# A four-layer transformer kernel on eight cores: order of the first loads, copies in eight jobs, and nine extra products

**Trace summary.** One profiled execution on the slowest core, in us unless ns is written; L12 is line 12 of the kernel. 1 busy time (PEld: TensorE's weight loads), 2 busy tenths in 40 slices (PEclk: granted clock), 3 DMA queues, 4 the chain that ended last, 5 costly groups with the idle time before them and its releaser, 6 DMA issues. The chain is left out here.

```text
span 280.3 us, 5058 instructions; the slowest of 8 cores (274.1 to 280.3 us)
## 1 busy us (share of the span) xinstructions
PE 236.8 (84%) x1652; PEld 162.2 (58%) x1652; DVE 197.8 (71%) x592; ACT 161.9 (58%) x325; POOL 106.0 (38%) x124
## 2 busy tenths in 40 slices
PE   0753798969898898499999999999999999775986
PEld 0420564526545575367876767686766858454675
DVE  4305569899999797499997993778776976422451
ACT  2160399978756555255763664794878579531533
POOL 7104858999548469003407920500101003110220
PEclk9996599999999999999999999999999999957679
DMA  6990004956936969901930000000000000000001
GB/s 134 212 84 22 0 7 88 126 104 112 130 61 98 125 99 123 127 6 43 127 128 5 0 0 4 2 4 0 3 0 4 0 5 0 4 0 0 0 0 40
DMA packets 6633, 14.18 MB, mean 51 GB/s; under 512 B 1706, under 2 KB 2602, under 8 KB 6602
## 3 DMA queue, kind: packets, MB, share of 16 engines
q0 software_dynamic: 3344, 8.43, 22.4%
...
## 5 line engine op out<-in xcount | busy, mean ns | idle before, releaser
L796 ACT ACTIVATE probs<-shared 128x512 f32<-128x512 f32 (+1 forms) x160 | 77.4, 564 | 41.7 <-PE shared L588 21.1
L977 DVE CUSTOM_DVE_ANT_0 shared<-shared,future_strip 128x128 f32<-128x128 f32 (+3 forms) x128 | 61.0, 503 | 5.3 <-PE shared L542 4.9
L542 PE MATMUL shared<-k,q 121*128 121x512 f32 (+2 forms) x192 | 60.2, 398 | 1.5 <-DVE mx L977 1.2
L564 PE MATMUL shared<-q,k 123*128 123x256 f32 x320 | 56.6, 302 | 5.2 <-DMA q<-m_parts 4.9
L564 PEld LDWEIGHTS shared<-q,k 123*128 123x128 f32 x320 | 47.1, 191 | 12.5 <-DMA q<-m_parts 6.4
L980 DVE TENSOR_REDUCE mx<-shared 128x1 f32<-128x512 f32 x64 | 43.9, 687 | 6.4 <-PE shared L542 6.2
L542 PEld LDWEIGHTS shared<-k,q 121*128 121x128 f32 x192 | 32.3, 190 | 15.4 <-issue 7.0
L1137 POOL TENSOR_TENSOR rstd<-var_eps,half_neg 128x2 f32<-128x2 f32 (+1 forms) x10 | 8.4, 835 | 85.0 <-DVE var_eps L905 85.0
L588 PE MATMUL shared<-probs,v_all 128*32 128x256 f32 (+1 forms) x640 | 38.9, 363 | 0.6 <-ACT probs L796 0.3
L588 PEld LDWEIGHTS shared<-probs,v_all 128*32 128x32 f32 x640 | 16.8, 109 | 17.8 <-issue 5.6
L521 PE MATMUL shared<-rope,pick 128*96 128x512 f32 x64 | 19.9, 441 | 3.1 <-DVE mx L977 1.4
...
(10 more groups left out here) (154 smaller groups left out, 382.4 us busy)
## 6 DMA issues: line engine op xcount, KB each, us to landing
...
```

Source lines behind the costliest of these rows:

```text
L542: give(nc.tensor.matmul(ps[:, 0:wide], q_stack[i // HB][0:FLAG_ROW + 1, HG * g + h, i % HB * P:(i % HB + 1) * P], k_stack[kh][0:FLAG_ROW + ...
L564: ins = nc.tensor.matmul(ps[:, hh * Q:(hh + 1) * Q], k_stack[j // HB][0:NROW, h, j % HB * P:(j % HB + 1) * P], q_stack[c * Q // H][0:NROW, ...
L796: freed(nc.scalar.activation(dst, src, ACT.Exp, scale=SCALE), "step", n)
L977: ins = nc.vector.tensor_tensor_reduce(ps, ps, future_strip[:, H - width:H], 1.0, NEVER, ALU.add, ALU.max, accum_out=dst)
```

**Old kernel.**

| | us |
|---|---|
| median of three runs | 282.79 |
| the profiled execution | 282.36 |
| its span, slowest core | 280.3 |
| spans of the eight cores | 274.1 to 280.3 |
| TensorE busy | 236.8 (84%) |
| VectorE busy | 197.8 (71%) |
| ScalarE busy | 161.9 (58%) |
| GpSimd busy | 106.0 (38%) |

**Computes.**

```python
x = L0_attn_a_x                                   # (4, 1024, 128), float32
x = x + attn_a(layernorm(x), ...)                 # latent attention with rope, 16 heads, causal
x = x + ffn(layernorm(x), W1, b1, W2, b2)         # ternary weights, gelu
x = x + attn_b(layernorm(x), ...)                 # recurrence over time, gated
x = x + ffn(layernorm(x), W1, b1, W2, b2)

# attn_a
kv_c = x @ W_kv
kv_c = kv_c * rsqrt(mean(kv_c * kv_c) + EPS) * g_kv
q_c = x @ W_q
k_content, v, q_content = heads(kv_c @ W_kdec), heads(kv_c @ W_vdec), heads(q_c @ W_qdec)
k_rope, q_rope = apply_rope(heads(x @ W_krope)), apply_rope(heads(q_c @ W_qrope))
q, k = concat([q_content, q_rope]), concat([k_content, k_rope])
attn = softmax(where(causal, q @ k.T * scale, -inf))
return (attn @ v) @ W_o
```

**Change tried.** The second half of x is loaded right behind the first, and ahead of both table halves. The load of `pick` waits for the rope weights, and the loads of the flag and mask rows of the stacks wait for the second table half; GpSimd does them in its list, behind its first `kv_mean` and behind its first `rotate`. The 24 content copies become eight jobs of three copies, each of which waits only for the content product that it reads. The lists of TensorE, ScalarE, VectorE, GpSimd and SyncE, and the banks of all products, are new: among other things, `rotate:0` to `rotate:2` stand ahead of `ln_apply:pro1` on VectorE (`ln:pro1` is still ahead of them), and both `content` products stand ahead of the first `restack`. Nine products of the tile `ones` with itself (`warm`, 128 x 128, float32), whose result nobody reads, stand in TensorE's list: one behind `piece:1`, seven in the last chain of small stages, one at the very end.

```diff
 def place_products():
...
-        if bank is not None:
+        if job[0] == "warm":
+            where[job] = (bank, had[bank] + 1, given[bank])
+        elif bank is not None:
...
+            def warm(n):
+
+                if n == 0:
+                    pe.wait_ge(pool_set, 1)
+                ps = take("warm", n)
+                nc.tensor.matmul(ps[:, 0:P], ones[:], ones[:], start=True, stop=True)
...
-            def flag_rows():
-                pool.dma_start(pick, head_picks.bitcast(F32R)).then_inc(picks_in, 16)
+            def rows():
+                pool.wait_ge(table_in[1], 16)
                 for half in range(2):
                     pool.dma_start(k_stack[half][FLAG_ROW:NROW, :, :], k_rows[:, half].bitcast(F32R)).then_inc(rows_in, 16)
                     row = q_stack[half][FLAG_ROW:FLAG_ROW + 1, :, :]
                     pool.dma_start(row, q_row[:, half].bitcast(F32R)).then_inc(rows_in, 16)
+
+            def picks():
+                pool.wait_ge(early_rope_in, 16)
+                pool.dma_start(pick, head_picks.bitcast(F32R)).then_inc(picks_in, 16)
...
-            def content_fill():
-
-                for x_ in range(2):
-                    read(sp, "content", 0, x_)
-                for g in GROUPS:
-                    for x_ in range(2):
-                        for rows, part in content_rows(0, g, x_):
-                            sp.dma_start(rows, part).then_inc(cont_in[g], 16)
+            def content_fill(g, x_):
+
+                read(sp, "content", 0, x_)
+                for rows, part in content_rows(0, g, x_):
+                    sp.dma_start(rows, part).then_inc(cont_in[g], 16)
...
             for k in range(2):
-                if k == 1:
-                    sp.wait_ge(early_rope_in, 16)
                 sp.dma_start(xs[:, k * HB:(k + 1) * HB, :], x[:, k * HB:(k + 1) * HB, :]).then_inc(x_in[k], 16)
-                cols = slice(k * H, (k + 1) * H)
-                sp.dma_start(table[:, :, cols], rope_table[:, :, cols]).then_inc(table_in[k], 16)
+            sp.dma_start(table[:, :, 0:H], rope_table[:, :, 0:H]).then_inc(table_in[0], 16)
+            sp.wait_ge(early_rope_in, 16)
+            sp.dma_start(table[:, :, H:T], rope_table[:, :, H:T]).then_inc(table_in[1], 16)
```

The heads of the new lists, and the end of TensorE's:

```diff
 DVE_TABLE
-ln:pro0 ln_apply:pro0 kv_mean:0 kv_scale:0 ln:pro1 rotate:0 ln_apply:pro1 rotate:1 low:0 rotate:2 stacked:0:3 low:1 rotate:3 content_low:0:1
+ln:pro0 ln_apply:pro0 kv_mean:0 kv_scale:0 ln:pro1 rotate:0 rotate:1 rotate:2 ln_apply:pro1 low:0 content_low:0:1 content_low:0:0 low:1 rotate:3
 POOL_TABLE
-flag_rows ln:pro0 kv_mean:0 ln:pro1 rotate:0 rotate:1 rotate:2 rotate:3 rotate:8 kv_mean:1 rotate:4 fill:8 rotate:5 rotate:9 rotate:6 rotate:10
+ln:pro0 kv_mean:0 picks ln:pro1 rotate:0 rows rotate:1 rotate:2 rotate:3 rotate:8 rotate:4 kv_mean:1 rotate:5 fill:8 rotate:9 rotate:6 rotate:10
 SP_TABLE
-content_fill split:0 split:1 split:2 split:3 split:4 split:5 split:6 split:7 split:8 split:9 ternary_load late_load split:10 split:11 split:12
+content_fill:0:0 content_fill:1:0 content_fill:2:0 content_fill:2:1 content_fill:3:0 content_fill:3:1 content_fill:0:1 content_fill:1:1 split:0
 PE_TABLE
+step:159@6 rwkv_out:1@5 values:75 values:76 values:77 values:78 values:79 warm:1@2 out:15@5 heads:3@7 ffn_bias:2:1@5 project:3@4 warm:2@1 warm:3@3
+warm:4@3 turn:ffn2_1@1 turn:ffn1_2@2 warm:5@0 warm:6@6 hidden:2:1:0@6 hidden:2:1:1@1 hidden:2:1:2@3 hidden:2:1:3@4 ffn_out:2:1 hidden:1:2:0@7
+turn:rwkv_2@4 rk:2@3 rv:2@1 hidden:1:2:1@3 hidden:1:2:2@0 rr:2@1 ffn_bias:1:2@1 warm:7@4 hidden:1:2:3@4 rwkv_out:2@5 ffn_out:1:2 turn:ffn2_2@2
+ffn_bias:2:2@3 hidden:2:2:0@1 hidden:2:2:1@6 hidden:2:2:2@0 hidden:2:2:3@7 ffn_out:2:2 warm:8@3
```

More of the change, by code:

```diff
@@ L89 @@
 PE_TABLE = """
[L90 to L133, removed]
@@ L134 @@
-hidden:2:2:2@0 hidden:2:2:3@6 ffn_out:2:2
+turn:pro0@7 kv:0@4 qT:0@2 raw:0@0 raw:1@6 raw:2@7 kvT:0@5 raw:3@2 content:0:1@4 content:0:0@3 restack:0:0@4 turn:pro1@0 restack:0:1@5 restack:0:2@3
+restack:0:3@1 raw:8@0 v:0@7 restack:1:0@6 kv:1@1 raw:4@0 restack:1:1@5 restack:1:2@4 restack:1:3@3 restack:2:0@7 raw:5@6 restack:2:1@2 restack:2:2@4
+raw:9@3 restack:2:3@1 raw:6@0 restack:3:0@7 restack:3:1@5 restack:3:2@4 restack:3:3@2 piece:0@5 piece:1@7 warm:0@6 piece:2@4 piece:3@6 raw:10@1
+kvT:1@2 restack:4:0@5 restack:4:1@3 raw:7@4 piece:4@5 piece:5@0 qT:1@6 piece:6@5 piece:7@7 restack:4:2@2 restack:4:3@3 v:1@6 piece:8@5 maximum:0@2
@@ new lines @@
+piece:9@1 piece:10@3 raw:11@0 piece:11@7 piece:12@1 piece:13@2 piece:14@3 piece:15@7 restack:5:0@6 restack:5:1@2 restack:5:2@1 maximum:1@4 raw:12@5
+piece:16@6 raw:13@0 restack:5:3@3 restack:6:0@4 restack:6:1@2 piece:17@7 restack:6:2@1 restack:6:3@4 piece:18@3 piece:19@2 piece:20@6 piece:21@1
+restack:7:0@7 piece:22@3 piece:23@2 restack:7:1@6 restack:7:2@1 restack:7:3@3 maximum:2@7 step:0@5 step:1@6 step:2@1 piece:24@3 piece:25@5 piece:26@2
+piece:27@6 piece:28@4 piece:29@7 step:3@3 content:1:1@2 piece:30@5 piece:31@1 piece:32@7 piece:33@4 piece:34@5 piece:35@3 raw:14@1 values:0@0 values:1
@@ new lines @@
+piece:36@7 step:4@5 piece:37@4 piece:38@6 piece:39@0 maximum:3@7 step:5@3 step:6@4 step:7@6 step:8@5 content:1:0@0 maximum:4@7 piece:40@3 raw:15@4
+piece:41@6 out:0@1 piece:42@7 step:9@5 step:10@3 values:2@6 values:3 values:4@5 piece:43@2 step:11@7 step:12@0 step:13@3 piece:44@2 step:14@1
+step:15@6 piece:45@0 piece:46@2 piece:47@7 out:1@3 values:5 step:16@1 step:17@0 step:18@2 out:2@5 piece:48@6 maximum:5@1 piece:49@7 values:6@4
+values:7 step:19@0 piece:50@6 step:20@1 piece:51@2 step:21@4 step:22@0 step:23@7 piece:52@1 piece:53@6 piece:54@4 piece:55@3 values:8@0 values:9
@@ new lines @@
+values:10 values:11 out:3@7 step:24@6 step:25@5 maximum:6@4 piece:56@1 piece:57@3 step:26@0 step:27@7 step:28@6 out:4@5 heads:0@2 piece:58@1
+piece:59@0 piece:60@3 step:29@4 piece:61@7 step:30@2 step:31@6 piece:62@5 piece:63@1 piece:64@0 piece:65@4 values:12@2 values:13 values:14 values:15
+maximum:7@5 piece:66@6 piece:67@1 piece:68@7 step:32@3 step:33@4 out:5@5 step:34@0 step:35@2 step:36@3 piece:69@6 step:37@4 step:38@5 piece:70@0
+piece:71@1 step:39@2 piece:72@6 piece:73@3 piece:74@7 values:16@5 values:17 piece:75@3 piece:76@1 piece:77@0 piece:78@2 step:40@7 step:41@6
@@ new lines @@
+project:0@4 piece:79@1 piece:80@3 step:42@0 step:43@7 step:44@6 step:45@1 piece:81@2 piece:82@0 maximum:8@3 values:18 values:19 piece:83@4 piece:84@3
+piece:85@2 step:46@7 out:6@5 piece:86@0 step:47@6 piece:87@4 piece:88@1 values:20@7 values:21 values:22 values:23 step:48@0 step:49@4 step:50@5
+out:7@3 step:51@7 piece:89@0 piece:90@6 piece:91@2 step:52@1 piece:92@3 heads:1@0 piece:93@5 piece:94@7 piece:95@6 step:53@4 step:54@1 project:1@0
+step:55@2 step:56@4 values:24@7 values:25 maximum:9@0 step:57@5 step:58@2 piece:96@3 piece:97@1 piece:98@6 piece:99@0 piece:100@5 step:59@4
@@ new lines @@
+piece:101@2 values:26 values:27 values:28 values:29 step:60@3 step:61@4 step:62@0 step:63@6 step:64@5 piece:102@7 piece:103@1 step:65@3 step:66@4
+step:67@2 piece:104@0 piece:105@6 piece:106@7 abs_sum@1 values:30@5 values:31 piece:107@6 piece:108@1 step:68@2 piece:109@7 piece:110@6 turn:ffn1_0@3
+piece:111@1 step:69@0 step:70@4 piece:112@7 step:71@1 maximum:10@2 piece:113@3 out:8@6 piece:114@0 piece:115@4 values:32 values:33 values:34 values:35
+piece:116@1 piece:117@3 piece:118@0 step:72@2 step:73@5 step:74@7 step:75@6 step:76@3 step:77@1 piece:119@4 piece:120@2 piece:121@5 step:78@0
@@ new lines @@
+step:79@7 step:80@4 step:81@6 piece:122@2 piece:123@3 values:36@5 values:37 piece:124@0 piece:125@3 piece:126@2 piece:127@7 piece:128@1 piece:129@4
+values:38 values:39 values:40 piece:130@2 hidden:0:1:0@7 piece:131@3 piece:132@0 piece:133@4 step:82@1 piece:134@2 piece:135@6 piece:136@7 out:9@3
+hidden:0:1:1@0 hidden:0:1:2@4 piece:137@2 piece:138@6 piece:139@0 hidden:0:1:3@7 piece:140@4 piece:141@2 ffn_bias:0:1@6 piece:142@0 maximum:11@7
+piece:143@4 ffn_out:0:1 maximum:12@7 step:83@4 step:84@1 step:85@0 step:86@2 step:87@7 piece:144@4 step:88@1 step:89@6 step:90@0 values:41 values:42@2
@@ new lines @@
+values:43 step:91@7 step:92@1 step:93@5 step:94@0 step:95@6 step:96@1 out:10@7 values:44 values:45 values:46 values:47 step:97@5 step:98@6 step:99@1
+step:100@7 step:101@2 piece:145@5 piece:146@4 piece:147@3 step:102@0 turn:rwkv_0@6 out:11@1 step:103@7 piece:148@5 piece:149@4 piece:150@2 piece:151@1
+values:48@0 values:49 values:50 step:104@5 step:105@7 step:106@2 piece:152@4 piece:153@1 step:107@3 step:108@6 piece:154@5 step:109@7 piece:155@2
+heads:2@4 piece:156@3 step:110@1 step:111@5 piece:157@4 piece:158@2 piece:159@6 rk:0@3 maximum:13@6 piece:160@2 project:2@4 values:51 values:52
@@ new lines @@
+values:53 values:54 values:55 step:112@5 step:113@3 step:114@7 out:12@1 step:115@0 step:116@5 turn:ffn1_1@6 step:117@3 step:118@1 step:119@4
+step:120@2 piece:161@7 piece:162@6 piece:163@0 values:56@5 values:57 values:58 values:59 piece:164@2 piece:165@7 piece:166@4 piece:167@0 piece:168@1
```

(73 more changed lines are left out.)

29 lines of the change are left out of this document (1 added, 28 removed).

**Outcome.** Run time went down by 6.3%.

The changed kernel took 264.77 us (median of four runs, 263.59 to 265.20) against 282.34 us for the kernel before in the same comparison: a ratio of 0.937, with a 95% interval of 0.933 to 0.941. That is 17.6 us faster. The forecast was 275 us with a range that ended at 270.5.

The account below looks back on a forecast made before the run. The prediction took TensorE, busy 161 of 174 us from 56 to 230 us, as the bound, with VectorE nearly as full to 150. Sum: 282.8 - 7 (opening) - 1 (ones) = 274.8, given as 275 us, likely 270.5 to 279.5.

Parts of the forecast that it names:

- the middle is full and its work is unchanged, so it moves as a block: Middle, 56 to 230 us: TensorE busy 161 of 174 us, so the stretch keeps its length and only starts earlier.
- 7 us net: Opening: gain from issuing the second half of x at once and keeping small-row loads out of the busy stretch.
- the rope product's earlier start: Opening: first rope product starts some 7.5 us earlier if the first table half is there by about 17.5 us.
- 1 for the clock: Opening: granted clock, which fell to 0.50 in VectorE's pause for x, stays up longer, worth about 1 us.
- GpSimd's new wait: Opening: GpSimd waits for the second table half between its first two rope units, a loss of 1.5 us.
- The content copies should stay ahead of the first scores: Before the first scores: content copies, made earlier and issued as they come free, stay ahead; no separate size given.
- 1 us for the products of ones: Tail: products of ones in TensorE's waits hold the clock up in part, a net gain of 1 us.

**Why the prediction was wrong.**

The forecast was 275 us and 264.8 were measured. The main cause of the miss is the middle of the kernel, which was forecast to keep its length and became 9.2 us shorter by its new job lists; that is nearly all of the 10.2 us between forecast and time.

**The step that failed is "the middle is full and its work is unchanged, so it moves as a block".** The forecast read 161 busy of 174 us on TensorE as a bound. From ScalarE's copy of the accumulator of attention stage 0 to that of stage 15 the kernel before needed 162.8 us and the kernel after 153.6 (means of eight cores), with the same 1,323 matmuls on each core. With the new lists and the old loads the stretch was 153.6 us as well, with the old lists and the new loads it was 162.9, and with the new lists without the products of ones it was 153.6: so it is the lists, neither the early loads nor the ones. It sits early: with the new order only up to stage 6 of 16 the stretch was 154.8 us. With the lists came the new order of the jobs, the new PSUM banks of the products and the content copies in eight jobs, and no run changed one of them without the others.

Where the time went is read from the traces of all eight kernels, over this same stretch. The idle time is length less TensorE's busy time; the last column is TensorE's wait for the small DMA copies that bring the row maxima into the stack `q` (means of eight cores, us):

```
kernel                                        length   idle   wait for the maxima
before                                         162.8    9.3         5.4
old lists, new loads                           162.9    9.4         5.5
new opening, old order behind it               167.9   13.1         9.1
new order until stage 6, then the old          154.8    4.4         0.9
new lists, old loads                           153.6    4.0         1.0
after                                          153.6    4.0         1.0
after, without products of ones                153.6    4.0         1.0
after, first group's content copied first      154.1    4.3         1.3
```

In every kernel with a long stretch this wait is long, and of the 9.2 us it makes up 4.4. It is one wait in the main, as the rows of one core (core 4) show. First a line of the timeline before the change, with the row maxima on their way by DMA; then the wait for such copies summed from stage 0 to 15 (us, times, longest), before and after:

```profile
112.73 0.61 PE L564 MATMUL shared<-q,k 123*128 123x256 f32 x2 [3.08 <-DMA q<-m_parts]
```

```profile
PE shared L564 <- DMA q<-m_parts: 4.6, 4, 3.1
```

```profile
PE shared L574 <- DMA q<-m_parts: 0.3, 1, 0.3
```

The two copies, 4 KB each, were issued from 104.30 us, while GpSimd's copies into the stacks kept the DMA engines full: the software queue alone took 105.3% of sixteen engines' time from 104 to 113 us. The next product in TensorE's fixed list needed them, so TensorE stood, and VectorE stood 3.15 us behind it. The Trainium skill, DMA: Bandwidth & Descriptors, Issuing engines are not separate DMA queues, says that DMAs started by ScalarE, SyncE or GpSimd run interleaved on the same 16 DMA engines, and this trace agrees: the pair of 4 KB copies of SyncE's queue was awaited 8.4 us after the issue of the first (104.30 to 112.73), while of a pair issued with the DMA engines idle (the second at 225.4 us) all packets had started by 227 us. After the change the DMA engines were as full from 106 to 118 us (shares of 0.93, 1.06 and 0.86), but other products stood in the list and TensorE was busy 11.7 of 12 us. The rows of core 4 (length, busy us of PE, PEld, DVE, ACT and POOL, then clock, DMA share, GB/s), before and then after:

```profile
110.00:114.00 4.00, 1.27 (x5) 1.17 (x6) 0.62 (x4) 0.60 (x1) 0.00 (x0) 0.87 1.05 130
114.00:118.00 4.00, 4.00 (x24) 3.54 (x24) 2.87 (x9) 2.27 (x5) 0.00 (x0) 0.70 0.49 54
```

```profile
106.00:110.00 4.00, 4.00 (x37) 2.90 (x36) 4.00 (x14) 2.21 (x6) 4.00 (x8) 1.00 0.93 145
110.00:114.00 4.00, 3.75 (x37) 2.75 (x36) 3.58 (x13) 1.89 (x4) 0.34 (x1) 1.00 1.06 124
114.00:118.00 4.00, 3.99 (x48) 2.62 (x47) 3.75 (x13) 2.34 (x7) 2.99 (x6) 1.00 0.86 107
```

On this core the pause had a second price: the granted clock was 0.87 from 110 to 114 us and 0.70 from 114 to 118. On core 0, after a longest wait of 3.4 us for such copies, it was 1.00 over the stretch.

The same core's windows, cut at the copies of stage 0, 4, 9 and 15, before and then after:

```profile
77.40:104.80 27.40, 23.36 (x182) 14.88 (x183) 24.75 (x75) 15.62 (x34) 19.52 (x28) 1.00 0.80 110
104.80:153.90 49.10, 45.66 (x415) 34.11 (x413) 40.76 (x145) 27.11 (x60) 18.41 (x25) 0.97 0.48 72
153.90:239.00 85.10, 84.02 (x731) 59.70 (x729) 64.78 (x185) 58.71 (x119) 14.45 (x15) 1.00 0.01 2
```

```profile
73.50:94.10 20.60, 20.11 (x172) 13.76 (x172) 18.95 (x64) 13.54 (x30) 13.12 (x21) 1.00 0.86 118
94.10:138.40 44.30, 42.26 (x402) 31.46 (x401) 40.95 (x143) 27.52 (x62) 20.08 (x28) 1.00 0.60 90
138.40:226.30 87.90, 87.30 (x752) 62.74 (x752) 67.99 (x195) 58.37 (x117) 16.17 (x16) 1.00 0.01 2
```

TensorE's idle time over the three windows was 4.0 + 3.4 + 1.1 = 8.6 us and is 0.5 + 2.0 + 0.6 = 3.1 us. The first two windows are 11.6 us shorter and the third is 2.8 us longer, partly since it now holds some 20 more of the matmuls. On the mean of the eight cores 5.4 of the 9.2 us are idle time (9.3 to 4.0 us) and 3.8 us are busy time (153.5 to 149.6 us). The clock is a part of the busy time: in the kernel before it was 1.00 over the stretch on one core alone (core 0, busy 151.9 us) and 0.98 or 0.99 on the other seven (busy 153.0 to 154.9 us); in the kernel after it was 1.00 on all. That leaves some 2 us of busy time (151.9 against 149.7 us on core 0) that the clock does not explain; ends of matmuls are modelled in the traces, and this part stays open. That the new lists give the 9.2 us is shown by the runs. That the wait for the maxima is the largest part of it is read from the traces of all the kernels; no run took it away by itself.

**The early loads are the right mechanism, but were taken too small.** The forecast gave the early load of x and the late small loads 7 us net: 7.5 for the rope product's earlier start, 1 for the clock, less 1.5 for GpSimd's new wait. With the loads changed alone, the kernel took 271.7 us, a ratio of 0.965 to the kernel before: about 10 us. The first rope product started 8.1 us earlier (16.88 against 24.98 us in the traces of the slowest cores), close to the estimate. GpSimd did not wait for the second table half, which had landed when it asked. It spent 2.2 us on issuing the row loads; it was busy 26.3 of the 28 us from 14 to 42 us in that kernel, so this may have cost something, and no run tells how much. The half clock went: before the change TensorE worked 24 to 36 us at 0.50 of full clock after its pause, and with the loads alone the clock is 1.00 from 14 to 42 us. How the 9.9 us up to the first score product split between the earlier start, the clock and the rest, the runs don't show. The Trainium skill, TensorE: Matmul & The Clock Gate, What's actually happening, has the array clock at 1.2 GHz after idleness and 2.4 GHz after sustained activity, and the trace agrees with these two levels: 0.50 behind a pause of 7.9 us, and 1.00 with the loads alone, where TensorE was busy 25.0 of the 28 us.

**The opening's new lists were given no cost, and they have one.** With the loads early in both, the old lists reach the accumulator copy of stage 0 at 69.0 us and the new ones at 72.2. The order of the content copies isn't the reason, since copying the first group first left stage 0 at 72.5 us; which of the moved jobs is was not settled. So the opening as a whole gave 6.7 us where 7 were forecast, and that is luck: the loads gave 9.9 us and the lists took 3.2, and the forecast had neither figure.

**"The content copies should stay ahead of the first scores" failed, but cost nothing that can be measured.** In the kernel after, TensorE waited 1.3 to 2.9 us for them ahead of its first score product on six of eight cores. Copying the first group first removed the wait, and the kernel took 264.9 us, the same.

**The tail was close.** The forecast had 1 us for the products of ones, and without them the kernel took 267.4 us and its tail, from the last accumulator copy on, was 1.0 us longer (35.0 against 34.0 us). The tail as a whole gave 2.0 us, the rest by its new order. In time the ones may be worth up to 2.6 us; the two ratios, 0.937 and 0.946 to the kernel before, have intervals that touch.

The sum in place of the forecast one, by the means of the traces: loads -9.9, lists in the opening +3.2, lists in the middle -9.2, order and ones in the tail -2.0, together -17.9 us of span, against 17.6 us of measured time.
